# Finishing the last three contraction tiles batch by batch, with the W stage interleaved and the layer norm's last step on VectorE alone (graph convolution, residual, layer norm; 8 cores)

## Chip, cores and metric

The kernel runs on all eight NeuronCores of one Trainium2 chip. The metric is device time in microseconds of the slowest core, from launch to the end. The median of three runs before the change is 103.73 us (103.42 to 103.82). The profiled execution, from which all rows below come, took 103.86 us; its slowest core, core 1, spans 102.1 us from the first to the last instruction. Engines are named as the profile names them: PE (TensorE matmul), PEld (its weight loads), DVE (VectorE), ACT (ScalarE), POOL (GpSimd), SP (the queue that issues the transfers).

## What is computed

```python
# x: (8, 2048, 128), adj: (2048, 2048), W: (128, 128), all float32
A = relu((adj + adj.T) * 0.5)
D = sum(A, axis=1)                      # where D > 0
d = D ** -0.5
L = eye(2048) - d[:, None] * A * d[None, :]
h = relu(einsum('nm,bmo->bno', L, einsum('bnf,fo->bno', x, W)))
out = layernorm(x + h)                  # over the last axis, eps 1e-5
```

## The kernel before, in words

**Split.** Each core computes 512 rows of the output (four tiles of 128, "own" tiles) for four of the eight batches. The contraction runs over 16 tiles of 128 nodes (T = 16). The product with L comes first and W after it: for each batch b, Y[b] = (scaled x) transposed times S, where S holds the core's 512 columns of the summed and rectified matrix, and Z = Y transposed times W. Every float32 product is made of three reduced ones, high times high, high times low, low times high (xh and xl are the two parts of x scaled by d, S_hi and S_lo those of S), so one tile of one batch is three matmuls (`products`, L579 to L585).

**Units.** Work after the contraction goes by five units: batches 0, 1 and 2 whole (512 columns), batch 3 in two halves (256 columns each). Each unit has an accumulator of its own in PSUM (Y, L142).

**Streaming phase (loop over k, 0 to 15).** The adjacency arrives in 16 shells. DVE adds the two halves, ACT rectifies and sums rows, DVE forms S_lo, POOL takes d = degree ** -0.5 (L257), ACT forms xh for tile k-1 (`x_hi`, L321), DVE forms xl (`x_lo`, L414). PE multiplies tile k-1 in step k for all five units (`all_products`, L594), and from step 11 on it first issues the column sum that the degree of tile k+1 needs (`column_sums`, L576, read by DVE at L469). So d of tile 15, and with it xh and xl of tile 15, depends on a column sum that stands on PE's queue behind all products of tile 12 and ahead of those of tile 13.

**The end of the contraction.** LAST (L39) says how many tiles are not multiplied for all units at once. With LAST = 2, tile 14 (after a wait for its operands) is multiplied in step 15 for unit 0 alone, and then the last loop of PE runs (L625 to L637): unit 0 gets tile 15; each later unit gets tiles 14 and 15; after the products of unit u comes the W stage of unit u-1 (`z_from_y`, L618, line L622).

```python
for k in range(T):
    ...
    if 1 <= k <= T - LAST:
        all_products(k - 1, k + 1 if OWN <= k < LATE - 1 else None)
    elif k > T - LAST:
        wait_for_operands(k - 1)
        products(k - 1, 0)
```

**ACT's last loop (L395 to L401).** `y_copied(u)` (L375) copies Y[u] from PSUM to SBUF, where PE reads it as weights of the W stage; then `z_relu(u-1)` (L382), four activations of 128 columns for a whole unit, writes the rectified Z into `res` (a part of far_sum's memory, so the profile calls it far_sum). After all units ACT normalises units 0, 1 and 2 (L390) with the scale and shift that POOL made (L303, L307).

**DVE's last loop (L539 to L543).** `statistics(u)`: add x (L517), bn_stats per tile (L520), bn_aggr per tile (L524), the negated mean for units 0 to 2 (L528), variance plus eps (L529). POOL then raises it to the power -0.5 (L303, `rstd`). `normalized(u)` (L535) on DVE is for units 3 and 4 only, one tensor_scalar per tile; that of unit u-1 stands behind the statistics of unit u.

**Output.** SP waits for the units in order and issues one transfer each (L239).

Of the kernel before, what the change touches and what calls it, by code (L numbers as in the profile page):

```python
# [20 lines left out]
ALU = mybir.AluOpType  # L21
ACT = mybir.ActivationFunctionType
# [3 lines left out]
P = 128  # L26
# [9 lines left out]
X_PROMPT = 8  # L36
X_LATE = 13
LATE = 12
LAST = 2  # L39


def shell_parts(k, T, OWN):
# [25 lines left out]
def gnn_resnorm(nc, x, adj, W, out):  # L68
    T, _, NB, F = x.shape
    OWN = out.shape[2]  # L70
# [7 lines left out]
    with ExitStack() as ctx:  # L78
        def sb(name, shape, dt=F32):
            return ctx.enter_context(nc.sbuf_tensor(name, shape, dt))  # L80

        def sem(name):
            return ctx.enter_context(nc.semaphore(name))
# [24 lines left out]
        mean_var = sb("mean_var", [P, NB, OWN, 2])  # L108
        vareps = sb("vareps", [P, NB, OWN])
        rstd = sb("rstd", [P, NB, OWN])  # L110
        mean_neg = sb("mean_neg", [P, NB, OWN])
        shift = sb("shift", [P, NB, OWN])


        units = [(b, 0, OWN) for b in range(NB - 1)] + [(NB - 1, 0, OWN // 2), (NB - 1, OWN // 2, OWN)]
        ACT_UNITS = [0, 1, 2]


        yT = far_sum[:, 0:NB]
# [29 lines left out]
        w_in = sem("w_in")  # L149
# [34 lines left out]
        mean_ready = sem("mean_ready")  # L184
        var_ready = sem("var_ready")
        rstd_done = sem("rstd_done")
        shift_ready = sem("shift_ready")
        out_ready = [sem(f"out_ready{u}") for u in range(len(units))]
        stored = sem("stored")
        N_CONSTS = 5  # L190
# [51 lines left out]
        @block.gpsimd  # L242
        def _(pool):
            pool.memset(ident[:, :], 0.0).then_inc(consts, 1)
            pool.wait_ge(consts, 1)
            pool.affine_select(out=ident[:, :], in_=ident[:, :], compare_op=ALU.not_equal, fill=1.0,
                               base=0, pattern=[[-1, P]], channel_multiplier=1).then_inc(consts, 1)
            pool.memset(ones[:, :], 1.0).then_inc(consts, 1)
            pool.memset(mhalf[:, :], -0.5).then_inc(consts, 1)

            pool.memset(V[:, :], TINY / P).then_inc(consts, 1)
            pool.wait_ge(consts, N_CONSTS)

            def inverse_root(k):

                pool.wait_ge(degree_ready, k + 1)
                pool.tensor_tensor(d[:, k:k + 1], degree[:, k:k + 1], mhalf[:, 0:1], ALU.pow).then_inc(d_ready, 1)  # L257

            def own_diagonal_relu(k):

                pool.wait_ge(own_added, k + 1)
                if k > 1:
                    pool.wait_ge(diag_ready, k - 1)
                pool.tensor_scalar(diag_relu[:, k % 2], own_sum[:, k, cols(k)], 0.0, None, ALU.max)\
                    .then_inc(diag_relu_done, 1)

            def own_diagonal(k):

                if k:
                    pool.wait_ge(diag_ready, k)  # L270
                pool.tensor_scalar(diag_degree[:, :], ident[:, :], degree[:, k:k + 1], None, ALU.mult)\
                    .then_inc(diag_scaled, 1)
                pool.wait_ge(diag_relu_done, k + 1)
                pool.wait_ge(diag_scaled, k + 1)
                if k > 1:
                    pool.wait_ge(diag_lo_done, k - 1)
                pool.tensor_tensor(diag[:, k % 2], diag_relu[:, k % 2], diag_degree[:, :], ALU.subtract)\
                    .then_inc(diag_ready, 1)

            for k in range(T):  # L280
                if 1 <= k <= OWN:
                    inverse_root(k - 1)
                    own_diagonal(k - 1)
                if k < OWN:

                    pool.wait_ge(shell_in[k][1], 16)
                    i, j = (FB - 1) * GT, T - GT
                    pool.tensor_tensor(far_sum[:, i:i + GT, cols(k)], by_tile(tiles(k, j, k, False, GT)),  # L288
                                       by_tile(tiles(k, k, j, True, GT)), ALU.add).then_inc(far_added_pool, 1)
                    own_diagonal_relu(k)  # L290
                elif k == OWN:

                    pool.wait_ge(d_ready, OWN)
                    pool.tensor_scalar(d_neg[:, :], d[:, 0:OWN], -1.0, None, ALU.mult).then_inc(d_neg_ready, 1)
                if k >= OWN:
                    inverse_root(k)

            def deviation(u):

                b, t0, t1 = units[u]  # L300
                t = slice(t0, t1)
                pool.wait_ge(var_ready, u + 1)
                pool.tensor_tensor(rstd[:, b, t], vareps[:, b, t], mhalf[:, t], ALU.pow).then_inc(rstd_done, 1)  # L303
                if u in ACT_UNITS:

                    pool.wait_ge(rstd_done, u + 1)
                    pool.tensor_tensor(shift[:, b, t], mean_neg[:, b, t], rstd[:, b, t], ALU.mult)\  # L307
                        .then_inc(shift_ready, 1)

            for u in range(len(units)):  # L310
                deviation(u)

        @block.scalar
        def _(act):
# [57 lines left out]
            def y_copied(u):  # L372
                b, t0, t1 = units[u]
                act.wait_ge(y_ready, u + 1)
                act.copy(yT[:, b, t0 * P:t1 * P], Y[u]).then_inc(yT_ready, 1)  # L375

            def z_relu(u):

                b, t0, t1 = units[u]
                act.wait_ge(z_ready, u + 1)  # L380
                for t in range(t0, t1):
                    last = act.activation(res[:, b, t], Z[u][:, (t - t0) * F:(t - t0 + 1) * F], ACT.Relu,  # L382
                                          scale=d_neg[:, t:t + 1])
                last.then_inc(z_relu_done, 1)

            def normalized(u):
                b, t0, t1 = units[u]
                act.wait_ge(shift_ready, ACT_UNITS.index(u) + 1)
                for t in range(t0, t1):
                    last = act.activation(res[:, b, t], res[:, b, t], ACT.Identity,  # L390
                                          scale=rstd[:, b, t:t + 1], bias=shift[:, b, t:t + 1])
                last.then_inc(out_ready[u], 1)

            act.wait_ge(d_neg_ready, 1)
            for u in range(len(units)):  # L395
                y_copied(u)
                if u:
                    z_relu(u - 1)
            z_relu(len(units) - 1)
            for u in ACT_UNITS:  # L400
                normalized(u)  # L401

        @block.vector
        def _(dve):
# [107 lines left out]
            def statistics(u):  # L512

                b, t0, t1 = units[u]
                t = slice(t0, t1)
                dve.wait_ge(z_relu_done, u + 1)
                dve.tensor_tensor(res[:, b, t], res[:, b, t], X[:, t, b], ALU.add).then_inc(res_ready, 1)  # L517
                dve.wait_ge(res_ready, u + 1)
                for i in range(t0, t1):
                    last = dve.bn_stats(stats[:, b, i], res[:, b, i])  # L520
                last.then_inc(stats_done, 1)
                dve.wait_ge(stats_done, u + 1)
                for i in range(t0, t1):
                    last = dve.bn_aggr(mean_var[:, b, i], stats[:, b, i])  # L524
                last.then_inc(mean_ready, 1)
                dve.wait_ge(mean_ready, u + 1)
                if u in ACT_UNITS:
                    dve.tensor_scalar(mean_neg[:, b, t], mean_var[:, b, t, 0], -1.0, None, ALU.mult)  # L528
                dve.tensor_scalar(vareps[:, b, t], mean_var[:, b, t, 1], EPS, None, ALU.add).then_inc(var_ready, 1)  # L529

            def normalized(u):
# [6 lines left out]

            for u in range(len(units)):  # L539
                statistics(u)  # L540
                if 0 < u and u - 1 not in ACT_UNITS:
                    normalized(u - 1)
            normalized(len(units) - 1)  # L543

# [1 line left out]
        def _(pe):  # L546
# [32 lines left out]
            def products(m, u):  # L579

                b, t0, t1 = units[u]
                for i, (xs, S) in enumerate(((xh, S_hi), (xh, S_lo), (xl, S_hi))):
                    last = pe.matmul(Y[u], xs[:, m % XRING, b * F:(b + 1) * F], S[:, m, t0 * P:t1 * P],  # L583
                                     start=(m == 0 and i == 0), stop=(m == T - 1 and i == 2))
                return last  # L585
# [39 lines left out]
            for u in range(len(units)):  # L625
                if u == 0:
                    wait_for_operands(T - 1)
                for m in range(T - LAST, T) if u else [T - 1]:
                    last = products(m, u)
                last.then_inc(y_ready, 1)  # L630
                if u == 1:

                    pe.wait_ge(w_in, 16)
                    pe.wait_ge(degree_ready, T)
                if u:
                    z_from_y(u - 1)
            z_from_y(len(units) - 1)  # L637


# [37 lines left out]
```

## Time and profile before

| | |
|---|---|
| time, median of 3 runs | 103.73 us (103.42 to 103.82) |
| time of the profiled execution | 103.86 us |
| span of its slowest core (core 1) | 102.1 us |
| spans of the eight cores | 100.6 to 102.1 us |
| busy on core 1: PE, DVE, ACT, POOL | 67.1, 70.2, 54.9, 41.7 us |
| granted TensorE clock, mean of each core | 0.936 to 0.960 |

The profiled execution lies 0.13 us above the median. Busy times are means over phases with different limits, so they say little about the end of the kernel, which the change touches; the timeline does. All eight cores run the same program on different data, and they show the same pattern in the last 22 us; core 1 is the latest.

In a row of the timeline the first number is the start in us from the start of the span, the second the time in us that the row covers (from the start of its first instruction to the end of its last, where it merges several), then engine, line, operation, output<-input, shapes and count; in brackets stands how long the engine had been idle before and who released it. Instructions of one engine overlap slightly, so the step from one start to the next is what a queue of them costs each.

### The profile page before, as it was taken

How to read it: one execution, taken by the hardware profiler on the slowest of the kernel's cores; microseconds unless marked ns; L12 is line 12 of the kernel's file. 1: busy time of each engine (PE TensorE's matmuls, PEld its weight loads, DVE VectorE, ACT ScalarE, POOL GpSimd, SP SyncE). 2: the span in 40 equal slices, each digit the busy share in tenths (PEclk: the TensorE clock that was granted, in tenths of full speed). 3: DMA queues.
4: the chain of work that ended last, by engine and by line, in shares of the span. 5: the costliest groups of instructions: out<-in, count | busy, mean ns of one | idle time of the engine just before them, and what ended most of it. 6: DMA issues, size and time to landing. Idle time of an engine off the chain costs nothing. (4 is left out here: it accounts for less than half of the span.)

```text
span 102.1 us, 1194 instructions; the slowest of 8 cores (100.6 to 102.1 us)
## 1 busy us (share of the span) xinstructions
PE 67.1 (66%) x348; PEld 54.6 (53%) x348; DVE 70.2 (69%) x143; ACT 54.9 (54%) x135; POOL 41.7 (41%) x50
## 2 busy tenths in 40 slices
PE   0030076079979691598867889897999999995000
PEld 0010055059748380486646667785888888993000
DVE  0060291692987947988979999999788540299980
ACT  5020027427474782628456496567765422788970
POOL 6000180980978957432433513443221130037760
PEclk9999999999999999669999999999999999999855
DMA  1989999999999999999999999999700000000145
GB/s 40 276 226 277 277 324 282 286 380 260 371 285 304 309 303 313 359 335 309 306 332 342 277 365 339 326 300 305 246 24 0 0 0 0 6 0 0 51 155 206
DMA packets 6054, 23.21 MB, mean 227 GB/s; under 512 B 672, under 2 KB 1312, under 8 KB 4896
## 3 DMA queue, kind: packets, MB, share of 16 engines
q1 hardware_dynamic: 6048, 23.14, 71.7%
q8 instruction: 3, 0.05, 0.2%
q14 instruction: 3, 0.02, 0.1%
HBM read 22.09 MB, written 1.05 MB: 227 GB/s over the span
## 5 line engine op out<-in xcount | busy, mean ns | idle before, releaser
L583 PE MATMUL psum<-S_hi,xh 128*128 128x512 f32 (+1 forms) x80 | 30.9, 386 | 6.3 <-DVE xl L414 5.8
L257 POOL TENSOR_TENSOR d<-degree,mhalf 128x1 f32<-128x1 f32 x16 | 16.1, 1006 | 35.9 <-DVE degree L469 26.3
L583 PE MATMUL psum<-S_lo,xh 128*128 128x512 f32 (+1 forms) x80 | 28.3, 354 | 0.0
L583 PE MATMUL psum<-S_hi,xl 128*128 128x512 f32 (+1 forms) x80 | 28.3, 354 | 0.0
L583 PEld LDWEIGHTS psum<-S_hi,xh 128*128 128x128 f32 x80 | 15.5, 194 | 9.9 <-DVE xl L414 8.2
L321 ACT ACTIVATE xh<-X,d 128x512 fp32r<-128x512 f32 x16 | 11.6, 723 | 13.1 <-issue 8.1
L553 PE MATMUL psum<-ident,far_sum 128*128 128x128 f32 x48 | 10.0, 355 | 12.0 <-DVE far_sum L436 11.1
L583 PEld LDWEIGHTS psum<-S_hi,xl 128*128 128x128 f32 x80 | 15.4, 192 | 2.2
L583 PEld LDWEIGHTS psum<-S_lo,xh 128*128 128x128 f32 x80 | 15.6, 195 | 1.7
L414 DVE SCALAR_TENSOR_TENSOR xl<-X,d,xh 128x512 fp32r<-128x512 f32 x16 | 14.0, 875 | 2.1 <-ACT xh L321 2.1
L553 PEld LDWEIGHTS psum<-ident,far_sum 128*128 128x128 f32 x48 | 7.1, 181 | 14.6 <-DVE far_sum L436 13.1
L350 ACT ACTIVATE psum<-psum 128x512 f32<-128x512 f32 x12 | 7.0, 583 | 12.8 <-PE psum L553 12.3
L364 ACT ACTIVATE shells<-shells 128x1536 f32<-128x1536 f32 (+11 forms) x12 | 10.7, 896 | 5.4 <-DVE shells L449 5.3
L449 DVE TENSOR_TENSOR shells<-shells 128x1536 f32<-128x1536 f32 (+11 forms) x12 | 12.2, 1020 | 1.0 <-DMA shells<-in_adj 1.0
L436 DVE TENSOR_TENSOR far_sum<-shells 128x512 f32<-128x512 f32 x8 | 7.8, 1022 | 5.4 <-DMA shells<-in_adj 5.4
L288 POOL TENSOR_TENSOR far_sum<-shells 128x512 f32<-128x512 f32 x4 | 6.9, 1724 | 9.7 <-DMA shells<-in_adj 9.6
L479 DVE TENSOR_TENSOR V<-V,shells 128x1408 f32<-128x1408 f32 (+10 forms) x11 | 10.4, 950 | 0.0
L303 POOL TENSOR_TENSOR rstd<-vareps,mhalf 128x4 f32<-128x4 f32 (+1 forms) x5 | 5.4, 1074 | 10.0 <-DVE vareps L529 10.0
L408 DVE SCALAR_TENSOR_TENSOR S_lo<-far_sum,S_hi 128x512 fp32r<-128x512 f32 x12 | 8.2, 686 | 0.3 <-ACT S_hi L331 0.3
L331 ACT ACTIVATE S_hi<-far_sum 128x512 fp32r<-128x512 f32 x12 | 7.4, 618 | 0.0
L517 DVE TENSOR_TENSOR far_sum<-far_sum,X 128x512 f32<-128x512 f32 (+1 forms) x5 | 2.9, 581 | 4.6 <-ACT far_sum L382 4.6
L576 PEld LDWEIGHTS psum<-ones,V 128*128 128x128 f32 x22 | 3.9, 202 | 3.8 <-issue 3.3
(43 smaller groups left out, 73.8 us busy)
## 6 DMA issues: line engine op xcount, KB each, us to landing
shells<-in_adj SPq DMA_DIRECT2D x5, 1536.0 KB, 11.0
X<-in_x SPq DMA_DIRECT2D x16, 256.0 KB, 11.8
shells<-in_adj SPq DMA_DIRECT2D x1, 1408.0 KB, 15.1
shells<-in_adj SPq DMA_DIRECT2D x1, 1280.0 KB, 14.2
shells<-in_adj SPq DMA_DIRECT2D x1, 1152.0 KB, 9.6
shells<-in_adj SPq DMA_DIRECT2D x2, 512.0 KB, 7.5
shells<-in_adj SPq DMA_DIRECT2D x1, 1024.0 KB, 13.0
shells<-in_adj SPq DMA_DIRECT2D x1, 896.0 KB, 11.1
```

Of the source, the lines that this page charges most:

```text
L257: pool.tensor_tensor(d[:, k:k + 1], degree[:, k:k + 1], mhalf[:, 0:1], ALU.pow).then_inc(d_ready, 1)
L321: act.activation(xh[:, k % XRING], X[:, k].rearrange("p b f -> p (b f)"), ACT.Copy, scale=d[:, k:k + 1]).then_inc(xh_ready, 1)
L331: act.activation(S_hi[:, k], own_sum[:, k] if k < OWN else far_sum[:, k - OWN], ACT.Relu, accum_out=row_part[:, k, 0:1]).then_inc(hi_done, 1)
L350: act.activation(far_T, far_T, ACT.Relu, accum_out=row_part[:, k, 1 + i:2 + i])\
L364: act.activation(far_row(k), far_row(k), ACT.Relu, accum_out=row_part[:, k, 1:2])\
L408: dve.scalar_tensor_tensor(out=S_lo[:, k], in0=own_sum[:, k] if k < OWN else far_sum[:, k - OWN], scalar=0.0, in1=S_hi32[:, k], op0=ALU.ma ...
L414: dve.scalar_tensor_tensor(out=xl[:, k % XRING], in0=X[:, k].rearrange("p b f -> p (b f)"), scalar=d[:, k:k + 1], in1=xh32[:, k % XRING], ...
L436: dve.tensor_tensor(far_sum[:, i * GT:(i + 1) * GT, cols(k)], by_tile(tiles(k, j, k, False, GT)), by_tile(tiles(k, k, j, True, GT)), ALU.a ...
L449: dve.tensor_tensor(far_row(k), far_row(k), tiles(k, k, k, True, T - k), ALU.add).then_inc(row_added, 1)
L479: dve.tensor_tensor(beyond, beyond, tiles(k, k, k + 1, False, T - k - 1), ALU.add)\
L553: last = pe.transpose(in_psum(name)[:, cols(i)], source, ident[:, :])
L583: last = pe.matmul(Y[u], xs[:, m % XRING, b * F:(b + 1) * F], S[:, m, t0 * P:t1 * P], start=(m == 0 and i == 0), stop=(m == T - 1 and i == 2))
```

## The change

LAST becomes 3, so tile 13 too is multiplied unit by unit: in step 14 PE does it for unit 0 alone, and each later unit gets tiles 13, 14 and 15. The W stage of unit u-1 moves from behind all products of unit u to behind the second of its three tiles (Z_AFTER = 2). On ACT, z_relu(u-1) now stands ahead of y_copied(u). ACT no longer normalises; DVE does so for all five units, that of unit u-1 behind the statistics of unit u, and the negated mean (DVE) and the shift (POOL), which only ACT's form needed, are gone.

```diff
--- before.py
+++ after.py
@@ -36,7 +36,8 @@
 X_PROMPT = 8
 X_LATE = 13
 LATE = 12
-LAST = 2
+LAST = 3
+Z_AFTER = 2
 
 
 def shell_parts(k, T, OWN):
@@ -108,12 +109,9 @@
         mean_var = sb("mean_var", [P, NB, OWN, 2])
         vareps = sb("vareps", [P, NB, OWN])
         rstd = sb("rstd", [P, NB, OWN])
-        mean_neg = sb("mean_neg", [P, NB, OWN])
-        shift = sb("shift", [P, NB, OWN])
 
 
         units = [(b, 0, OWN) for b in range(NB - 1)] + [(NB - 1, 0, OWN // 2), (NB - 1, OWN // 2, OWN)]
-        ACT_UNITS = [0, 1, 2]
 
 
         yT = far_sum[:, 0:NB]
@@ -184,7 +182,6 @@
         mean_ready = sem("mean_ready")
         var_ready = sem("var_ready")
         rstd_done = sem("rstd_done")
-        shift_ready = sem("shift_ready")
         out_ready = [sem(f"out_ready{u}") for u in range(len(units))]
         stored = sem("stored")
         N_CONSTS = 5
@@ -301,11 +298,6 @@
                 t = slice(t0, t1)
                 pool.wait_ge(var_ready, u + 1)
                 pool.tensor_tensor(rstd[:, b, t], vareps[:, b, t], mhalf[:, t], ALU.pow).then_inc(rstd_done, 1)
-                if u in ACT_UNITS:
-
-                    pool.wait_ge(rstd_done, u + 1)
-                    pool.tensor_tensor(shift[:, b, t], mean_neg[:, b, t], rstd[:, b, t], ALU.mult)\
-                        .then_inc(shift_ready, 1)
 
             for u in range(len(units)):
                 deviation(u)
@@ -383,22 +375,12 @@
                                           scale=d_neg[:, t:t + 1])
                 last.then_inc(z_relu_done, 1)
 
-            def normalized(u):
-                b, t0, t1 = units[u]
-                act.wait_ge(shift_ready, ACT_UNITS.index(u) + 1)
-                for t in range(t0, t1):
-                    last = act.activation(res[:, b, t], res[:, b, t], ACT.Identity,
-                                          scale=rstd[:, b, t:t + 1], bias=shift[:, b, t:t + 1])
-                last.then_inc(out_ready[u], 1)
-
             act.wait_ge(d_neg_ready, 1)
             for u in range(len(units)):
-                y_copied(u)
                 if u:
                     z_relu(u - 1)
+                y_copied(u)
             z_relu(len(units) - 1)
-            for u in ACT_UNITS:
-                normalized(u)
 
         @block.vector
         def _(dve):
@@ -524,8 +506,6 @@
                     last = dve.bn_aggr(mean_var[:, b, i], stats[:, b, i])
                 last.then_inc(mean_ready, 1)
                 dve.wait_ge(mean_ready, u + 1)
-                if u in ACT_UNITS:
-                    dve.tensor_scalar(mean_neg[:, b, t], mean_var[:, b, t, 0], -1.0, None, ALU.mult)
                 dve.tensor_scalar(vareps[:, b, t], mean_var[:, b, t, 1], EPS, None, ALU.add).then_inc(var_ready, 1)
 
             def normalized(u):
@@ -538,7 +518,7 @@
 
             for u in range(len(units)):
                 statistics(u)
-                if 0 < u and u - 1 not in ACT_UNITS:
+                if u:
                     normalized(u - 1)
             normalized(len(units) - 1)
 
@@ -627,13 +607,13 @@
                     wait_for_operands(T - 1)
                 for m in range(T - LAST, T) if u else [T - 1]:
                     last = products(m, u)
+                    if u and m == T - LAST + Z_AFTER - 1:
+                        if u == 1:
+
+                            pe.wait_ge(w_in, 16)
+                            pe.wait_ge(degree_ready, T)
+                        z_from_y(u - 1)
                 last.then_inc(y_ready, 1)
-                if u == 1:
-
-                    pe.wait_ge(w_in, 16)
-                    pe.wait_ge(degree_ready, T)
-                if u:
-                    z_from_y(u - 1)
             z_from_y(len(units) - 1)
```

## Rows read from the trace of the kernel before

**Rows 1.** The chain of waits, core 1: start us, us, what; two of its pieces.

```profile
80.96 5.62 PE psum L583 x27
...
98.93 0.35 DVE far_sum L535
```

**Rows 2.** Timeline of DVE, core 1, 80 to 100 us.

```profile
81.29 0.75 DVE L414 SCALAR_TENSOR_TENSOR xl<-X,d,xh 128x512 fp32r<-128x512 f32 x1
83.29 0.75 DVE L414 SCALAR_TENSOR_TENSOR xl<-X,d,xh 128x512 fp32r<-128x512 f32 x1 [1.25 <-ACT xh L321]
88.68 0.69 DVE L517 TENSOR_TENSOR far_sum<-far_sum,X 128x512 f32<-128x512 f32 x1 [4.64 <-ACT far_sum L382]
...
90.73 0.17 DVE L528 TENSOR_SCALAR mean_neg<-mean_var 128x4 f32<-128x4 f32 x1
90.81 0.16 DVE L529 TENSOR_SCALAR vareps<-mean_var 128x4 f32<-128x4 f32 x1
90.95 0.69 DVE L517 TENSOR_TENSOR far_sum<-far_sum,X 128x512 f32<-128x512 f32 x1
...
96.67 0.42 DVE L517 TENSOR_TENSOR far_sum<-far_sum,X 128x256 f32<-128x256 f32 x1
...
98.00 0.60 DVE L535 TENSOR_SCALAR far_sum<-far_sum,mean_var,rstd 128x128 f32<-128x128 f32 x2
98.93 0.60 DVE L535 TENSOR_SCALAR far_sum<-far_sum,mean_var,rstd 128x128 f32<-128x128 f32 x2 [0.33 <-POOL rstd L303]
```

**Rows 3.** Timeline of PE, core 1, 80.7 to 88 us.

```profile
80.82 0.48 PE L583 MATMUL psum<-S_hi,xh 128*128 128x512 f32 x1
...
81.59 0.39 PE L583 MATMUL psum<-S_hi,xh 128*128 128x512 f32 x1
...
82.95 0.28 PE L583 MATMUL psum<-S_hi,xh 128*128 128x256 f32 x1
...
83.66 0.40 PE L583 MATMUL psum<-S_hi,xh 128*128 128x512 f32 x1
...
84.82 0.39 PE L583 MATMUL psum<-S_hi,xl 128*128 128x512 f32 x1
...
86.41 1.05 PE L622 MATMUL psum<-Wsb,far_sum 128*128 128x128 f32 x8
87.22 0.48 PE L583 MATMUL psum<-S_hi,xh 128*128 128x512 f32 x1
```

**Rows 4.** Timeline of ACT and POOL, core 1, 84.5 to 103 us.

```profile
85.30 0.59 ACT L375 COPY far_sum<-psum 128x512 f32<-128x512 f32 x1 [2.05 <-PE psum L583]
...
87.50 1.15 ACT L382 ACTIVATE far_sum<-psum,d_neg 128x128 f32<-128x128 f32 x4 [0.30 <-PE psum L622]
...
89.77 1.15 ACT L382 ACTIVATE far_sum<-psum,d_neg 128x128 f32<-128x128 f32 x4 [0.30 <-PE psum L622]
...
90.79 0.39 ACT L375 COPY far_sum<-psum 128x256 f32<-128x256 f32 x1
...
91.05 1.47 POOL L303 TENSOR_TENSOR rstd<-vareps,mhalf 128x4 f32<-128x4 f32 x1 [8.61 <-DVE vareps L529]
...
94.11 4.74 ACT L390 ACTIVATE far_sum<-far_sum,shift,rstd 128x128 f32<-128x128 f32 x12
...
98.17 0.72 POOL L303 TENSOR_TENSOR rstd<-vareps,mhalf 128x2 f32<-128x2 f32 x1 [0.38 <-DVE vareps L529]
```

**Rows 5.** Timeline of the SP queue, core 1, from 99 us on.

```profile
98.88 1.29 SPq L239 DMA_DIRECT2D out<-far_sum  x3
```

**Rows 6.** Timeline of PE, core 1, 40 to 47 us.

```profile
42.08 0.80 PE L583 MATMUL psum<-S_hi,xh 128*128 128x512 f32 x1 [3.35 <-DVE xl L414]
```

**Rows 7.** Busy time by window, core 1: us, busy per engine, clock (PEclk), DMA share, GB/s.

```profile
42.00:43.00 1.00, 0.92 (x2) 0.83 (x3) 1.00 (x3) 0.53 (x2) 0.68 (x1) 0.50 0.90 300
```

**Rows 8.** Timeline of PE, core 5, 58 to 61 us.

```profile
60.01 0.50 PE L583 MATMUL psum<-S_hi,xh 128*128 128x512 f32 x1 [1.27 <-DVE xl L414]
```

**Rows 9.** Busy time by window, core 5, same columns as group 7.

```profile
60.00:61.00 1.00, 0.99 (x4) 0.85 (x5) 1.00 (x2) 0.49 (x2) 0.67 (x1) 1.00 1.01 348
```

## The prediction

> **What bounds the kernel now.** I read the chain of waits first, from its end backwards. Before 86.6 us it runs through PE without a gap (5.62 us of products from 80.96), and its last pieces are DVE's: the last normalisation starts at 98.93 [rows 1]. So there are two parts to look at: PE up to the first W stage, DVE from there on. The timeline of DVE shows the second part. DVE waits 4.64 us for the first rectified Z, starts at 88.68, and from then until 99.53 (98.93 + 0.60) its only idle time is 0.33 us, for POOL's last power [rows 2]. These 10.85 us are one queue on one engine. ACT's twelve normalisations run beside it and end at 98.85 (94.11 + 4.74) [rows 4], before DVE does: they are hidden. The timeline of PE shows the first part: after the last column sum PE multiplies tile 13 for all five units from 80.82 to 83.66, then tiles 14 and 15 for unit 0 [rows 3]. DVE has xl of tile 14 ready at 82.04 and that of tile 15 at 84.04 [rows 2], just ahead of PE. Tile 13's products for the later units fill PE's time until the last operands come.
>
> **Prices.** A step from one 512-column product to the next is 0.23 us (six steps, 81.59 to 82.95 = 1.36), the six half-width ones cost 0.71 (82.95 to 83.66) [rows 3]. ACT starts to copy Y 0.48 us after the last product of a unit starts (84.82 [rows 3] to 85.30 [rows 4]) and takes 0.59. The W stage takes 0.81 of PE's queue (86.41 to 87.22) [rows 3], and with the longer step of the product behind it I take 0.89. ACT's rectifying starts 1.09 after it (87.50), DVE's statistics 1.18 after that (88.68 [rows 2]); the next ACT instruction can start 1.02 after the rectifying did (89.77 to 90.79) [rows 4].
>
> **The change, step 1: unit 0 gets ready.** PE does tile 13 for unit 0 alone (80.82 to 81.59). The wait for tile 14 now shows: xl lands at 82.04, I add 0.1 for the wake-up, so PE idles some 0.5 us and multiplies until 82.90. The wait for tile 15 shows too: xl lands at 84.04, PE idles 1.2 us, and the last product of unit 0 starts at 84.66 instead of 84.82. Nothing that these operands depend on moves, as the last column sum stands ahead of tile 13 in both orders. Behind these two waits stand tile 13's products for units 1 to 4, 2.07 us of work (83.66 less 81.59) that used to fill them. So the gain of this step is 0.16 us, and PE owes 2.07 us.
>
> **Step 2: the W stage inside the unit.** Unit 1's tiles 13 and 14 run from 84.89 to 86.25; Y of unit 0 is copied by 85.73, so PE does not wait, and the W stage starts at 86.25 (before: 86.41). ACT rectifies from 87.34, DVE starts at 88.52: 0.16 us earlier than before. In the old order PE did not wait for the copy there either (copied at 85.89, W stage at 86.41), so the moved W stage by itself hides nothing that was open at unit 0. Next: unit 1's tile 15 until 87.83, unit 2's tiles 13 and 14 until 89.19. Y of unit 1 is copied from 88.36 (ACT is free 1.02 after 87.34) to 88.95. W stage of unit 1 at 89.19, rectifying at about 90.28, and DVE can begin unit 1 at 91.46. But it has finished unit 0's statistics at 88.52 + 2.19 = 90.71. So DVE idles 0.75 us: normalisation of unit 0 stands behind the statistics of unit 1 on its queue, and can't fill the hole. What is late is PE, which has 2.95 us of work per unit (nine products and the W stage) where it had 2.26. For unit 2, Y is copied from 91.30 to 91.89 behind unit 1's rectifying, the W stage starts at 91.94 (PE idles about 0.5 us, queued behind: unit 3's and 4's products), and DVE can begin unit 2 at 94.21. It is free only at 94.6. From there on DVE never waits for PE or ACT again: units 3 and 4 are half the work for PE, and DVE has a full normalisation besides each statistics.
>
> **Step 3: DVE's queue.** Removed: three negated means, 0.08 us each as steps in the queue (90.73 to 90.81) [rows 2], 0.24 in all. Added: normalisation of three whole units, four instructions each. Two of them take 0.60 (98.00) and one 0.35 [rows 1], so the step is 0.25; four are 3 x 0.25 + 0.35 = 1.10, less an overlap of 0.05 with what follows: 1.05, three times 3.15 us. None of it is covered, as DVE has no idle time for them in its order. POOL's power for a unit (1.47 us at most [rows 4]) runs beside the next unit's statistics (2.19), so its wait is covered; it has 0.7 us to spare, and is exposed only at the last unit, as now [rows 2, 4]. The dropped shift on POOL (L307) and the dropped activations of ACT are off the path: worth nothing.
>
> Before, unit 4's statistics start 96.67 - 88.68 = 7.99 after the first. After: 88.52 + 7.99 - 0.24 + 0.75 + 3.15 = 100.17. The rest is unchanged, 99.53 - 96.67 = 2.86, so DVE ends at 103.03 instead of 99.53: **3.50 us later.**
>
> **Step 4: output.** SP issues the last three transfers in a heap of 1.29 us from 98.88 to 100.17 [rows 5], since unit 2's output, made by ACT, comes only then and SP takes them in order; the last one starts some 0.2 us after its data are ready. In the new order the outputs come at about 94.7, 97.8, 100.2, 102.1 and 103.0, and the last one finds the queue free. I take 0.15 off, between 0 and 0.3. Sum: +3.35. The profiled execution (103.86) would become 107.2; it lies 0.13 above the median, so the median becomes 103.73 + 3.35 = **107.1**.
>
> **Bounds of what the trace does not show.** Wake-up of PE after an operand: 0 to 0.2 instead of 0.1, so 0.1 either way. The step between normalisations: 1.00 to 1.15 a unit (no overlap, or the 0.60 for two with more of it), so -0.15 to +0.3. The hole at unit 1: 0.4 to 1.2, since it is a difference of two long paths; my value is the trace's own steps. Output: 0 to 0.3. Together 2.6 to 4.4, and 0.3 us for the spread of the runs.
>
> **Rivals.**
> (a) *TensorE's clock falls.* PE now has two waits (0.5 and 1.2 us) and works less densely after them. In this trace a pause of 3.35 us on core 1 [rows 6] stands with a granted clock of 0.50, 1.2 GHz, around its end [rows 7]; a pause of 1.27 us on core 5 [rows 8] left it at 1.00, 2.4 GHz [rows 9]. The new pauses are like the second. If the clock fell during units 0 to 2, a product step would at most double, to 0.46; six to nine products on the path to DVE's first or second unit cost 1.4 to 2 us more: 108.5 to 109.1. Chance 0.08. The Trainium skill, TensorE: Matmul & The Clock Gate, section on HAM oscillation, warns of this: bursts of matmuls broken by waits for operands can drop to the low clock and start cold each time. [...]
> (b) *ACT becomes the bound at unit 2.* The copy of Y is now queued behind the rectifying of the unit before. For it: PE idles 0.5 us there by my own steps. Against: DVE is free only 0.4 us after unit 2 is ready. From more than 0.4 us of further delay it decides; one late W stage (0.89) would give +0.5: 107.6. Chance 0.10.
> (c) *The operands are not the limit*, and unit 0 is ready the full 2.07 us sooner. Then DVE begins 1.91 us earlier than in my sum: 105.2. Against: 84.04 is DVE's own row. Chance 0.05.
> (d) *Faster:* unit 0 is ready 2.07 us sooner and DVE's new waits for Z swallow the normalisations whole, as they would if the hole recurred at each unit and normalisation were in it: 103.73 - 2.07 - 0.24 = 101.4. It decides only where DVE's holes exceed about 1.1 us in all in the old order (3.15 less 2.07); the trace has 0.33. Chance 0.03.
> (e) *No difference:* the end hangs on the output transfers or on something that neither order changes. DVE's end and SP's last issue lie 0.2 us apart, which speaks against it: 103.7. Chance 0.02.
>
> **The numbers.** My forecast 0.72, (a) 0.08, (b) 0.10, (c) 0.05, (d) 0.03, (e) 0.02. Within 0.5% (0.52 us) is about what a measurement of this kernel can't tell from no change. Faster 0.03, same 0.02, slower 0.95. The range for 8 in 10 takes my forecast with its bounds and (b): 106.1 to 108.4; (a) and (c) to (e) lie outside.
>
> **What would show it.** In the profile after: PE idle before tile 14's and tile 15's first products (0.5 and 1.2 us, released by xl); the first statistics at about 88.5, on the scale of core 1 before; one DVE hole of about 0.75 us before unit 1's addition and none before units 2 to 4; sixteen normalisations of 0.35 us at L535's place; clock 1.00 until PE ends; three-and-a-half us more between DVE's first addition and its last instruction, 14.5 instead of 10.85. I am wrong if DVE's first addition comes over 1 us earlier, if holes recur at later units, or if the normalisations' step is far from 0.25.

## Result, and the profile after

The kernel after takes 107.49 us (median of 4, 107.2 to 108.04) beside 103.78 us for the kernel before (4 runs): ratio 1.036, 95% interval 1.030 to 1.042. It is slower, inside the predicted range (106.1 to 108.4) and 0.4 us above the forecast of 107.1. The profiled execution took 107.66 us; its slowest core is core 5. Some executions of a kernel run in a slower state, in which the cores of one die take over 1% longer: all ratios here compare fast executions alone, and e4 below has two slow ones among its four, the profiled one too.

Cores and executions differ by 1 to 2 us in how early the streaming phase ends, so I use the start of tile 15's xl as zero for each core. On that scale all eight cores of a profile agree within 0.06 us on where DVE and ACT start and end (in e4 too), and what the change did can be read without that scatter. Before, zero is at 83.29 on core 1 [rows 2]; after, it is at 83.26 on core 5, so that the numbers of the two timelines can be compared almost as they stand.

PE, core 5 of the kernel after (timeline; lines are numbered anew, L563 is `products`, L602 the W stage):

```profile
80.80 0.48 PE L563 MATMUL psum<-S_hi,xh 128*128 128x512 f32 x1
...
82.07 0.50 PE L563 MATMUL psum<-S_hi,xh 128*128 128x512 f32 x1 [0.34 <-DVE xl L396]
...
84.07 0.50 PE L563 MATMUL psum<-S_hi,xh 128*128 128x512 f32 x1 [1.03 <-DVE xl L396]
...
84.64 0.40 PE L563 MATMUL psum<-S_hi,xl 128*128 128x512 f32 x1
...
86.25 1.05 PE L602 MATMUL psum<-Wsb,far_sum 128*128 128x128 f32 x8
87.05 0.48 PE L563 MATMUL psum<-S_hi,xh 128*128 128x512 f32 x1
...
89.19 1.05 PE L602 MATMUL psum<-Wsb,far_sum 128*128 128x128 f32 x8
...
91.95 1.16 PE L602 MATMUL psum<-Wsb,far_sum 128*128 128x128 f32 x8 [0.31 <-ACT far_sum L367]
```

Against [rows 3]: tile 13 for unit 0 starts at 80.80 as before, then PE waits for xl twice. From one product's usual step to the next these waits are 0.5 and 1.2 us; the bracket gives 0.34 and 1.03, since it counts from the modelled end of the matmul. Unit 0's last product starts at 84.64, its W stage at 86.25 (before 86.41), unit 1's at 89.19, unit 2's at 91.95. All four are the prediction's numbers within 0.02 us.

ACT's copy and rectifying around the second W stage, same core:

```profile
87.33 1.15 ACT L374 ACTIVATE far_sum<-psum,d_neg 128x128 f32<-128x128 f32 x4 [1.62 <-PE psum L602]
88.35 0.61 ACT L367 COPY far_sum<-psum 128x512 f32<-128x512 f32 x1
90.28 1.15 ACT L374 ACTIVATE far_sum<-psum,d_neg 128x128 f32<-128x128 f32 x4 [1.32 <-PE psum L602]
91.30 0.60 ACT L367 COPY far_sum<-psum 128x512 f32<-128x512 f32 x1
...
97.05 0.63 ACT L374 ACTIVATE far_sum<-psum,d_neg 128x128 f32<-128x128 f32 x2 [0.80 <-PE psum L602]
```

The copy of unit 2 (91.30) can only start when unit 1 is rectified, and PE waits for it; ACT is done at 97.68, where it used to normalise until 98.85.

DVE, same core (L499 is the addition, L515 the normalisation):

```profile
83.26 0.75 DVE L396 SCALAR_TENSOR_TENSOR xl<-X,d,xh 128x512 fp32r<-128x512 f32 x1 [1.25 <-ACT xh L313]
88.51 0.69 DVE L499 TENSOR_TENSOR far_sum<-far_sum,X 128x512 f32<-128x512 f32 x1 [4.50 <-ACT far_sum L374]
...
91.46 0.69 DVE L499 TENSOR_TENSOR far_sum<-far_sum,X 128x512 f32<-128x512 f32 x1 [0.73 <-ACT far_sum L374]
...
93.59 1.11 DVE L515 TENSOR_SCALAR far_sum<-far_sum,mean_var,rstd 128x128 f32<-128x128 f32 x4
94.61 0.69 DVE L499 TENSOR_TENSOR far_sum<-far_sum,X 128x512 f32<-128x512 f32 x1
...
97.75 0.42 DVE L499 TENSOR_TENSOR far_sum<-far_sum,X 128x256 f32<-128x256 f32 x1
...
100.11 0.42 DVE L499 TENSOR_TENSOR far_sum<-far_sum,X 128x256 f32<-128x256 f32 x1
...
101.44 0.60 DVE L515 TENSOR_SCALAR far_sum<-far_sum,mean_var,rstd 128x128 f32<-128x128 f32 x2
102.37 0.60 DVE L515 TENSOR_SCALAR far_sum<-far_sum,mean_var,rstd 128x128 f32<-128x128 f32 x2 [0.33 <-POOL rstd L300]
```

Against [rows 2]: the first addition at 88.51 (88.68 before); one hole of 0.73 us before unit 1's, released by ACT, and no bracket at the later additions: the queue is full. Four normalisations take 1.11 us, and the next addition starts 1.02 after the first of them (93.59 to 94.61). DVE ends at 102.97; measured from zero, 19.71 us instead of 16.24: **3.47 us more, where the sum had 3.50.**

The clock stayed at its upper level (1.00, 2.4 GHz) through both waits, and on all eight cores it is 1.00 from 81 to 90 us (busy time by window, core 5: us, PE, PEld, DVE, ACT, POOL, clock, DMA share, GB/s):

```profile
82.00:84.00 2.00, 0.96 (x3) 0.48 (x3) 0.75 (x2) 0.72 (x1) 0.42 (x1) 1.00 0.00 0
84.00:86.00 2.00, 1.93 (x8) 1.61 (x9) 0.02 (x1) 0.59 (x1) 0.00 (x0) 1.00 0.00 0
```

From DVE's end to the span's end it is less than before, 2.14 us instead of 2.62 (medians of the eight cores). The last output transfer, same core:

```profile
103.00 0.33 SPq L236 DMA_DIRECT2D out<-far_sum  x1
```

It is issued 0.03 us after DVE's end. Before, three issues stood in a row behind ACT's end at 98.85 [rows 4], from 98.88 to 100.17 [rows 5], and the last of them started 0.18 us after DVE's. So in the kernel before it was ACT's queue, by this small margin, that set the last issue, and not DVE's. But the time of the whole lies further above the slowest span: 2.34 to 2.60 us in the four runs, where it is 1.74 to 1.84 in all 40 runs of the kernel before whose spans are listed. The two partly cancel: 3.47 - 0.48 + 0.74 = 3.73, measured 3.71 (107.49 less 103.78).

### The profile page after: what moved, and what is told of

It is laid out like the page before. It is cut to its first block and busy times, and to the rows that moved or that the text cites. A ratio compares the mean times of both kernels' runs of the same rounds, so it can differ in the third digit from the quotient of the medians.

```text
span 105.1 us, 1188 instructions; the slowest of 8 cores (103.5 to 105.1 us)
## 1 busy us (share of the span) xinstructions
PE 67.9 (65%) x348; PEld 54.1 (52%) x348; DVE 73.4 (70%) x152; ACT 50.1 (48%) x123; POOL 40.6 (39%) x47
## 3 DMA queue, kind: packets, MB, share of 16 engines
HBM read 22.09 MB, written 1.05 MB: 220 GB/s over the span
## 5 line engine op out<-in xcount | busy, mean ns | idle before, releaser
L563 PE MATMUL psum<-S_hi,xh 128*128 128x512 f32 (+1 forms) x80 | 30.9, 387 | 8.2 <-DVE xl L396 7.7
L563 PE MATMUL psum<-S_lo,xh 128*128 128x512 f32 (+1 forms) x80 | 28.3, 354 | 0.0
L563 PE MATMUL psum<-S_hi,xl 128*128 128x512 f32 (+1 forms) x80 | 28.3, 354 | 0.0
L563 PEld LDWEIGHTS psum<-S_hi,xh 128*128 128x128 f32 x80 | 15.5, 194 | 12.6 <-DVE xl L396 10.9
L563 PEld LDWEIGHTS psum<-S_hi,xl 128*128 128x128 f32 x80 | 15.3, 192 | 2.1
L563 PEld LDWEIGHTS psum<-S_lo,xh 128*128 128x128 f32 x80 | 15.5, 194 | 1.7
L300 POOL TENSOR_TENSOR rstd<-vareps,mhalf 128x4 f32<-128x4 f32 (+1 forms) x5 | 4.5, 906 | 15.4 <-DVE vareps L509 15.4
L374 ACT ACTIVATE far_sum<-psum,d_neg 128x128 f32<-128x128 f32 x16 | 4.7, 368 | 5.8 <-PE psum L602 5.8
L499 DVE TENSOR_TENSOR far_sum<-far_sum,X 128x512 f32<-128x512 f32 (+1 forms) x5 | 2.9, 582 | 5.2 <-ACT far_sum L374 5.2
```

## Experiments

All ratios are to the kernel before, run beside it on the same chip. The times in the three middle columns are us from zero, the start of tile 15's xl, and within 0.02 us of the median of the eight cores; the last issue is SP's last output transfer. "Above the span" is the time less the span of the slowest core, median.

| kernel | ratio (95% interval) | DVE starts, ends | ACT ends | last issue starts | above the span |
|---|---|---|---|---|---|
| before | 1 | 5.39, 16.24 | 15.55 | 16.42 | 1.80 |
| after | 1.036 (1.030 to 1.042) | 5.25, 19.71 | 14.42 | 19.74 | 2.54 |
| e1, DVE normalises alone | 1.034 (1.028 to 1.040) | 5.40, 19.17 | 10.93 | 19.20 | 2.55 |
| e2, after with ACT's normalisation | 1.032 (1.030 to 1.035) | 5.25, 17.46 | 19.02 | 19.89 | 1.85 |
| e3, LAST = 3 alone | 1.017 (1.014 to 1.020) | 5.93, 17.46 | 17.14 | 18.02 | 1.77 |
| e4, interleaving alone | 1.031 (1.024 to 1.037) | 5.09, 17.21 | 18.77 | 19.66 | 1.80 |
| e5, after with LAST = 2 | 1.033 (1.028 to 1.037) | 5.09, 19.47 | 14.17 | 19.50 | 2.48 |
| e6, 9 normalisations left out | 1.015 (1.010 to 1.020) | 5.25, 17.89 | 14.41 | 17.92 | 2.34 |
| e7, filler on ACT | 1.033 (1.030 to 1.037) | 5.25, 19.71 | 15.52 | 19.74 | 2.52 |
| e8, one Identity | 1.039 (1.036 to 1.042) | 5.25, 19.71 | 14.42 | 19.73 | 2.50 |
| e9, filler on ACT, late | 1.035 (1.028 to 1.042) | 5.25, 19.70 | 20.32 | 19.74 | 2.54 |
| e10, outputs in a heap | 1.038 (1.031 to 1.045) | 5.25, 19.72 | 14.42 | 19.77 | 2.40 |
| e11, unit 2 shared | **0.995 (0.991 to 0.998)** | 5.39, 16.27 | 14.75 | 16.30 | 1.79 |
| e12, a multiplication on POOL | 1.031 (1.025 to 1.038) | 5.25, 19.72 | 14.41 | 19.73 | 2.05 |

The table holds two kinds of end. In before, e2, e3 and e4, where ACT normalises last, the last issue starts 0.88 us after ACT's end, behind two other issues. In the others it starts 0.02 to 0.03 us after DVE's end.

### The parts one by one (e1 to e4)

**e1.** The kernel before, `ACT_UNITS` empty: VectorE normalises everything, and POOL's shift and DVE's negated mean go too.

```diff
-        ACT_UNITS = [0, 1, 2]
+        ACT_UNITS = []
```

> The kernel before, with all five units normalised by VectorE and nothing else changed. Theory (VectorE's queue carries the end, the hole in it comes from the reordering on PE): VectorE's first addition stays 5.39 us after the start of tile 15's xl, no hole at unit 1 over 0.1 us, its work grows by 3.15 less 0.24, so 2.9 us, less 0.15 to 0.4 at the output: 106.3 to 106.6 us, ratio 1.026. Rival (PE's waits are what costs, VectorE had room): ratio under 1.01.

DVE ends 2.93 us later than before, as the sum has it. Its timeline, core 4:

```profile
87.52 0.69 DVE L517 TENSOR_TENSOR far_sum<-far_sum,X 128x512 f32<-128x512 f32 x1 [4.64 <-ACT far_sum L382]
...
89.78 0.69 DVE L517 TENSOR_TENSOR far_sum<-far_sum,X 128x512 f32<-128x512 f32 x1
...
91.91 1.11 DVE L535 TENSOR_SCALAR far_sum<-far_sum,mean_var,rstd 128x128 f32<-128x128 f32 x4
92.94 0.68 DVE L517 TENSOR_TENSOR far_sum<-far_sum,X 128x512 f32<-128x512 f32 x1
```

No bracket before 89.78: without the reordering there is no hole. The ratio is above the expected 1.026 chiefly by the 0.75 us more above the span, which the expectation did not have.

**e2.** The kernel after, but ACT's `normalized`, POOL's shift and DVE's negated mean are back (the code of the kernel before).

```diff
             z_relu(len(units) - 1)
+            for u in ACT_UNITS:
+                normalized(u)
```

> The kernel after, but ScalarE normalises units 0 to 2 at the end of its queue as before. Theory: this wins nothing back, because ScalarE gets to its twelve normalisations only when the last W stage is rectified, 97.7 on the scale of the profile after where it was 94.1, so they end at 102.4 and the last three outputs leave in a heap behind them: 107.2 to 108.0 us, ratio 1.036 (1.032 to 1.042), with VectorE done at about 100.7. Rival (VectorE's normalisation is the whole cost and it simply adds): 104.3 us, ratio 1.006.

```profile
95.94 0.62 ACT L383 ACTIVATE far_sum<-psum,d_neg 128x128 f32<-128x128 f32 x2 [0.80 <-PE psum L623]
96.46 4.71 ACT L391 ACTIVATE far_sum<-far_sum,shift,rstd 128x128 f32<-128x128 f32 x12
```

DVE now ends 2.25 us sooner than in the kernel after, and nothing comes of it: ACT's twelve normalisations start only behind the last rectifying and end at 19.02, against 15.55 before. ACT's end, the last issue and the span's end all move by 3.5 us against before. The expected 1.036 lies just outside the interval, 0.004 high. The rival, by which normalisation is the whole cost, would have given 1.006 and is ruled out.

**e3.** `LAST = 3` in the kernel before, nothing else.

> The kernel before with LAST = 3 alone. Theory: PE reaches unit 0's W stage at 86.94 instead of 86.41 (scale of core 1 before), VectorE starts 0.5 us later and has a hole of 0.67 us at unit 1, none later; no more work on any engine: +1.2 us, 105.0 us, ratio 1.011. Rival (PE's owed 2.07 us come through whole at every unit): +2.1 us, ratio 1.020. Rival (unit 0 earlier, so faster): ratio under 1.000.

DVE starts 0.54 us later, has one hole of 0.66 and ends 1.22 later: the expectation's steps. The time grew by more, ratio 1.017 instead of 1.011. What the expectation lacked is ACT's end, which comes 1.6 us later (17.14 instead of 15.55) and takes the last issue with it (18.02 instead of 16.42). Core 5:

```profile
95.08 4.71 ACT L390 ACTIVATE far_sum<-far_sum,shift,rstd 128x128 f32<-128x128 f32 x12
```

```profile
99.49 0.60 DVE L535 TENSOR_SCALAR far_sum<-far_sum,mean_var,rstd 128x128 f32<-128x128 f32 x2 [0.33 <-POOL rstd L303]
```

```profile
99.81 1.29 SPq L239 DMA_DIRECT2D out<-far_sum  x3
```

ACT ends at 99.79, and 0.02 us later SP starts three issues in a row that end at 101.10, 1.01 us after DVE's end (100.09).

**e4.** The two moves on PE and ACT, at LAST = 2 (the comment is added; the lines of the old place of `z_from_y` go):

```diff
+                    if u and m == T - LAST + Z_AFTER - 1:   # Z_AFTER = 1
...
+                        z_from_y(u - 1)
```
```diff
-                y_copied(u)
                 if u:
                     z_relu(u - 1)
+                y_copied(u)
```

> The kernel before with only the W stage moved inside the unit (behind the first of the two tiles) and ScalarE's rectifying ahead of its copy. Theory: VectorE starts 0.47 us earlier, then has two holes of 0.5 us, and would end 0.7 us later; but ScalarE's last rectifying moves from 94.1 to 97.0, its normalisations end at 101.8 and bound the kernel: +2.5 to +3.0 us, ratio 1.026. Rival (interleaving hides the copy's latency and gains): ratio 0.995 or less.

DVE starts 0.30 us earlier (not 0.47), then has two holes of 0.58 and ends 0.97 later (not 0.7); ACT ends at 18.77 and is the bound. So with ACT normalising last, the interleaving alone costs about as much as the whole change.

### How far the parts add up (e5, e6)

**e5.** The kernel after with `LAST = 2` and `Z_AFTER = 1`.

> The kernel after with LAST = 2 and Z_AFTER = 1 (PE's old share of the last tiles, everything else as after). Theory: measured from the start of tile 15's xl, VectorE starts at 5.1 us instead of 5.25, a hole of 0.5 to 0.6 us at unit 1 stays, then a full queue; it ends at 19.5 instead of 19.7, so LAST is worth 0.2 us once VectorE's queue is the limit: ratio 1.034 to the kernel before. Rival (the third tile held back is a cost of its own, as it was alone): 1.2 us or more off the kernel after, ratio 1.025.

DVE starts 0.16 us earlier and ends 0.24 us earlier than in the kernel after. So even the first result comes sooner without the third tile held back: what the kernel after wins at its start against before (0.14 us) comes from the W stage's new place. The third tile held back is worth 1.22 us at DVE's end alone (e3) and 0.24 here: the hole at unit 1 is there in both orders (0.65 and 0.73), and behind it the queue is full.

**e6.** The kernel after; of units 0 to 2 only the last tile of each is normalised, so nine of sixteen normalisations are left out of the computation.

```diff
-                for t in range(t0, t1):
+                for t in range(t0, t1) if u > 2 else [t1 - 1]:
```

> The kernel after, of whose normalisation of units 0 to 2 three tiles in four are left out (9 of 16 instructions; those output tiles stay un-normalised). Theory: 9 x 0.26 = 2.3 us of VectorE's queue go, but it then waits 0.4 to 0.5 us for unit 2's Z, so it ends 1.8 us earlier, 17.9 us after the start of tile 15's xl: ratio 1.018. Rival (the queue has no second limit close behind): 2.3 us, ratio 1.013. Rival (the reordering on PE costs most): under 1 us off, ratio over 1.026.

```profile
93.32 0.34 DVE L515 TENSOR_SCALAR far_sum<-far_sum,mean_var,rstd 128x128 f32<-128x128 f32 x1
94.05 0.69 DVE L499 TENSOR_TENSOR far_sum<-far_sum,X 128x512 f32<-128x512 f32 x1 [0.39 <-ACT far_sum L374]
```

DVE ends 1.82 us earlier, not 9 x 0.26 = 2.3: with room in its queue it runs into a second hole of 0.39 us, before unit 2, which the full queue had hidden. It is this end that tells: the ratio's interval, 1.010 to 1.020, holds both the expected 1.018 and the rival's 1.013.

### The time above the span (e7 to e10, e12)

The kernel after, e1, e5 and e6 share something no timeline shows: 0.5 to 0.75 us more between span and time, 0.74 in the kernel after. Five edits tried to find its cause. **e7** adds twelve activations behind the last rectifying, **e8** one Identity at the start, **e9** the twelve of e7 behind a wait for the last rstd (comment added):

```diff
+            act.wait_ge(rstd_done, len(units))          # e9 only
+            for i in range(12):
+                act.activation(filler[:, i:i + 1], ones[:, :], ACT.Copy)
```

> The kernel after with twelve one-column copies on ScalarE behind its last rectifying, off every chain. Question: in the kernel after and in e1 the time lies 2.54 us above the slowest span, in all kernels in which ScalarE normalises 1.80. Theory A (it goes with the number of ScalarE's instructions or how they are fetched): the difference falls to 1.8 and the ratio from 1.036 to 1.029. Theory B (it goes with the function that ScalarE used, Identity with a tile as bias): 2.54 stays, ratio 1.036.

> The kernel after with one one-column Identity activation (scale and bias from a tile) on ScalarE behind the first activation, where ScalarE waits for data anyway. Theory A (number of instructions): time minus slowest span stays 2.54, ratio 1.036. Theory B (the function): it falls to 1.8, ratio 1.029.

> The kernel after with twelve one-column copies on ScalarE that wait for the last rstd, so ScalarE ends within 0.5 us of VectorE as it does in the kernel before, off the chain of the outputs. Question as in e7: time minus slowest span. Theory C (it grows when ScalarE has been done for long): it falls from 2.5 to 1.8, ratio 1.029. Theory D (it grows when the outputs leave one at a time instead of in a heap): 2.5 stays, ratio 1.036.

**e10** lets unit 2's transfer wait for unit 3's result as well (`sp.wait_ge(out_ready[3], 1)`):

> The kernel after, of whose SP queue the transfer of unit 2 also waits for unit 3's result, so that the last three transfers are issued within 1.3 us as before. Theory C: time minus slowest span stays 2.5. Theory D: it falls to 1.8. In both the span grows by up to 0.3 us, since the last transfer shares the queues with two others: ratio 1.038 under C, 1.031 under D.

All four leave it at a median of 2.4 to 2.5: it goes neither with the number of ACT's instructions, nor its function, nor its early end, nor, beyond 0.15 us, with the spacing of the outputs. **e12** gives POOL back a multiplication behind each of the first three rstd:

```diff
+                if u < 3:
+                    pool.wait_ge(rstd_done, u + 1)
+                    pool.tensor_tensor(shift[:, b, t], vareps[:, b, t], rstd[:, b, t], ALU.mult)
```

> The kernel after with one multiplication of 128x4 on POOL behind each of the first three rstd, as the shift was before (its result is not read). Question as in e7: time minus slowest span, which is 1.8 in every kernel so far with POOL's shift and ScalarE's normalisation and 2.3 to 2.6 in every one without both. Theory G (it goes with POOL's program): 1.8 and a ratio of 1.029. Otherwise (it goes with neither ScalarE's count, function or end, nor with POOL's): 2.5 and 1.036, and the cause stays open. VectorE's steps do not change in either case.

DVE's steps are unchanged and the difference falls to 2.05 (2.02 to 2.18 in four runs, against 2.34 to 2.60 in the kernel after and 2.20 at least in any kernel without POOL's three). So three small instructions on POOL, which delay nothing in the timeline, go with 0.5 of the 0.74 us. Why, and what makes the rest, stays open: ACT's normalisation and DVE's negated mean were not put back beside them one at a time. The ratio's interval (1.025 to 1.038) does not tell this kernel from the kernel after.

### A version that beats both (e11)

The kernel before, with VectorE relieved of vareps (POOL adds eps itself) and unit 2 shared between ACT (tiles 0, 1) and DVE (tiles 2, 3). The main lines, with comments added and others left out:

```diff
+                pool.tensor_scalar(vareps[:, b, t], mean_var[:, b, t, 1], EPS, None, ALU.add).then_inc(var_ready, 1)
...
-                for t in range(t0, t1):                       # ACT, normalized
+                for t in range(t0, t1 if u < 2 else t1 - 2):
...
-                if 0 < u and u - 1 not in ACT_UNITS:          # DVE
-                    normalized(u - 1)
-            normalized(len(units) - 1)
+            normalized(2, 2)
+            normalized(3)
+            normalized(4)
```

SP waits for two signals ahead of unit 2's transfer.

> The kernel before, made shorter where its queues are full: POOL adds eps itself, ScalarE normalises two of unit 2's four tiles and VectorE the other two, behind the statistics of unit 4 and ahead of its last two normalisations. Theory (the end hangs on VectorE's queue and on the heap of three outputs behind ScalarE): measured from the start of tile 15's xl, VectorE ends at 15.9 us instead of 16.24 and ScalarE at 14.8 instead of 15.55, the last transfer is issued 0.6 us earlier: 0.4 to 0.6 us faster, ratio 0.995 (0.993 to 0.997), if the time above the span stays 1.8; 1.001 if it grows as in the kernel after. Rival (the end hangs on the output's landing alone): ratio 1.000.

```profile
97.42 1.08 DVE L538 TENSOR_SCALAR far_sum<-far_sum,mean_var,rstd 128x128 f32<-128x128 f32 x4
98.90 0.60 DVE L538 TENSOR_SCALAR far_sum<-far_sum,mean_var,rstd 128x128 f32<-128x128 f32 x2 [0.40 <-POOL rstd L306]
```

103.07 us (12 runs) beside 103.62 (17 runs): ratio 0.995, interval 0.991 to 0.998, faster by about the 0.5 us expected. The steps to it were not the expected ones. DVE does not end earlier (16.27 beside 16.24): it waits 0.40 us for the last rstd. And the last issue starts 0.12 us earlier, not 0.6. What is won lies behind DVE: ACT ends 0.8 us sooner, so SP has issued unit 2 before and the last issue starts 0.03 us after DVE's end (16.30, before 16.42). It takes 0.34 us instead of 0.44, and from its end to the span's end it is 1.79 us instead of 2.00: the span ends 18.43 after zero instead of 18.86.

## Why the prediction held, and which step missed

**Bound.** Right for the kernel after: one queue on DVE from the first rectified Z. e1 lengthens that queue and costs 2.93 us at its end; e6 shortens it and wins 1.82. For the kernel before it was not the whole of it: ACT's normalisations, which the prediction calls hidden because they end before DVE, set SP's last issue through the three issues behind them, 0.18 us after DVE's end. e3 shows what this is worth: there ACT's end moved by 1.6 us and the last issue with it, where DVE's moved by 1.22.

**Step 1, unit 0.** Right: two waits of PE for xl, 0.5 and 1.2 us, and a first addition 0.14 us earlier on the common scale (5.25 beside 5.39), forecast 0.16. The prediction lays this gain on the third tile held back, and says that the moved W stage hides nothing at unit 0. The runs show the reverse: the third tile alone makes DVE start 0.54 us later (e3), the moved W stage alone 0.30 earlier (e4).

**Step 2, the W stage and the hole.** Right: 0.73 us at unit 1 (forecast 0.75), none later. e6 shows the second hole that the forecast put 0.4 us below the surface.

**Step 3, the queue.** Right: 1.02 us for each unit's normalisations (forecast 1.05). The end of DVE came 3.47 us later, forecast 3.50.

**Step 4, output, was mis-sized.** Forecast 0.15 us less, with a bound of 0 to 0.3; measured 0.48, outside the bound. The forecast had the wait of the last issue, and that went as it said: the issue starts 0.02 us after DVE's end instead of 0.18. It lacked two things. The issue itself takes 0.34 us instead of 0.44, and from its end to the span's end it is 1.78 us instead of 2.00. In e10, where two others leave just ahead of it, this last stretch is 1.90. Transfers issued late, after and before (the DMA view from 99 us on, with the size and median us to landing):

```profile
out<-far_sum SPq DMA_DIRECT2D x2, 128.0 KB, 1.7
```

```profile
out<-far_sum SPq DMA_DIRECT2D x2, 128.0 KB, 2.0
```

**What the sum lacked.** It took what lies around the span (1.76 us in the profiled execution) as fixed, without a reason. It grew by 0.74 us, the larger of the two errors, and its cause is open. Together (0.74 - 0.33) they make the 0.4 us between 107.1 and 107.49; that the total came so close owes something to their opposite signs.

**Rivals.** (a) The clock did not fall. Waits of 1.03 us and less left it at 1.00. The bursts that start cold in the Trainium skill (TensorE: Matmul & The Clock Gate, HAM oscillation) are broken by longer waits than these, so it is no warning for this change, as the prediction took it to be, and the trace agrees. (b) ACT was not the bound at unit 2 in the kernel after, but e2 and e4 show that it becomes the bound as soon as it also normalises. (c), (d) and (e) did not occur: the operands were the limit, no hole took up a normalisation, and the difference is clear.

## What to carry over

Before work is moved onto an engine, count its free time behind the point where its queue starts, in the old order and in the new one: DVE had 0.33 us there for 3.15 us of new work. Parts of such a change don't add up: alone they cost 3.4, 1.7 and 3.1 per cent, together 3.6, because not the same queue ends last in each: DVE's in e1 and in the kernel after, ACT's with the issues behind it in e3 and e4; undoing one of them (e2) gave back almost nothing, 1.032 beside 1.036. An engine that ends a little before the last one is not hidden yet if other work waits behind it: in the kernel before, the start of the last issue stood 0.88 us behind ACT's end. And the products held back to get a first result sooner had filled the waits for the last operands: holding the third tile back brought nothing sooner, as e5, without it, both starts and ends earlier. Whether it pays where the operands are already there was not run.

## What the runs showed of the hardware

- POOL's power over 128x4 takes 1.02 us in the kernel after where DVE is idle at its start, and 1.03 to 1.04 where it is normalising, but 1.47 [rows 4], or 1.53 and 1.39 in e1 and e3, where DVE's addition of two SBUF tensors (0.69 us) is running when the power starts. In these cases it ends 0.87 us after the addition ends. An addition that starts later, 0.5 to 0.65 us into the power, lengthens neither. From e3, where the addition starts 0.58 us into the first power and 0.17 us ahead of the second:

```profile
90.94 1.02 POOL L303 TENSOR_TENSOR rstd<-vareps,mhalf 128x4 f32<-128x4 f32 x1 [9.13 <-DVE vareps L529]
...
93.88 1.39 POOL L303 TENSOR_TENSOR rstd<-vareps,mhalf 128x4 f32<-128x4 f32 x1 [1.61 <-DVE vareps L529]
```

  The Trainium skill, GPSIMD Engine Reference, Specifications, has POOL share its SBUF interfaces with VectorE and names instructions with two SBUF inputs as a source of contention; the rows agree for the addition where it is running first, by 0.4 to 0.5 us. They show 0.02 us beside the normalisation.
- Time and span of the slowest core do not differ by a constant: 1.74 to 1.91 us over all runs of one group of kernels, 2.20 to 2.63 in the other, and 2.02 to 2.18 with three small POOL instructions added. A forecast from spans alone can be off by that.
